# Two bf16 products ahead of each expert tile of a graph network's first layer

## The edit

Before the three products of each step, TensorE streams 512 columns of the sorting flags (bf16, already in SBUF) twice against 128 columns of the same flags, into the bank p_s, which nobody reads by then. The wait for `placed` makes sure that VectorE has read p_s first.

```diff
+                flags = S.hot_hi.rearrange("p t h -> p (t h)")
+
+                def keep_streaming():
+                    for _ in range(2):
+                        pe.matmul(p_s[:, :], flags[:, 0:P], flags[:, 0:512], start=True, stop=True)
+
+                pe.wait_ge(placed, 1)
                 for i in range(ET + 2):
+                    keep_streaming()
                     if i < ET:
                         turn_rows(i)
                     if 1 <= i <= ET:
```

## The program it belongs to

```python
idx = jnp.argmax(logits, axis=-1)                 # one of E = 32 experts, D = 256, H = 64
w1t = jnp.take(W1, idx, axis=0)
h = jax.nn.relu(jnp.einsum('nd,ndh->nh', xf, w1t) + jnp.take(b1, idx, axis=0))
w2t = jnp.take(W2, idx, axis=0)
out = jax.nn.relu(jnp.einsum('nh,nhd->nd', h, w2t) + jnp.take(b2, idx, axis=0))
```

## Baseline

| what | value |
| --- | --- |
| time, median of 3 runs | 3182.31 us (3182.11 to 3183.93) |
| profiled execution, its own time | 3188.52 us |
| span of its profile | 3186.8 us |
| granted TensorE clock, mean of the span | 0.621 |
| TensorE busy / weight loads | 1576.2 us (49%) / 1086.7 us (34%) |
| VectorE, ScalarE, GpSimd busy | 1790.8, 1021.1, 1830.3 us |

### Its profile

The page is one execution under the profiler, slowest core; times in us unless marked ns, Lnnn a source line. Parts: engine busy times, 40 slices in busy tenths (PEclk is TensorE's granted clock), DMA queues, the critical chain, the costliest instruction groups (busy, mean ns, idle before and its releaser), DMA issues. The chain is left out here.

```text
span 3186.8 us, 25796 instructions
## 1 busy us (share of the span) xinstructions
PE 1576.2 (49%) x6453; PEld 1086.7 (34%) x6453; DVE 1790.8 (56%) x3968; ACT 1021.1 (32%) x3006; POOL 1830.3 (57%) x1848
## 2 busy tenths in 40 slices
PE   5773466316494584833333333332019299960082
PEld 4332344215263243512222222222015187750062
DVE  6666677665542424626999999999632710000825
ACT  3443233301121111005776677667101122220031
POOL 3777557763763463777777777777240047777020
PEclk8776567555555697555555555555555589985596
DMA  7765446623553241107888888888310011111011
GB/s 243 249 205 183 134 149 217 197 73 115 163 168 118 65 151 56 61 2 221 273 278 279 275 274 277 281 275 274 127 24 0 15 40 10 9 10 9 0 53 40
DMA packets 188973, 445.52 MB, mean 140 GB/s; under 512 B 47511, under 2 KB 105153, under 8 KB 181743
## 3 DMA queue, kind: packets, MB, share of 16 engines
q0 software_dynamic: 96800, 241.68, 26.5%
q1 hardware_dynamic: 82461, 193.54, 16.6%
q10 hardware_dynamic: 9586, 8.93, 0.9%
HBM read 289.25 MB, written 164.89 MB: 143 GB/s over the span
## 5 line engine op out<-in xcount | busy, mean ns | idle before, releaser
L356 POOL DMA_INDIRECT f_rows<-s_table,graph_src x416 | 427.8, 1028 | 215.3 <-issue 106.1
L1791 POOL DMA_INDIRECT ae_kv<-s_keys_values,graph_src x416 | 400.7, 963 | 131.0 <-issue 111.6
L1848 ACT ACTIVATE ae_kv<-ae_kv,ae_arg 128x64 f32<-128x64 f32 x1664 | 402.6, 333 | 1.7
L1360 POOL DMA_INDIRECT s_sorted<-sort_z_record,sort_z_place_i x260 | 272.2, 1047 | 131.5 <-issue 77.4
L2220 POOL DMA_INDIRECT a_ring<-s_gat,a_ring_i x281 | 266.9, 950 | 98.2 <-issue 84.0
L1806 PE MATMUL ae_p_t<-ae_types_bf,ae_pick 52*64 52x512 bf16 x104 | 65.5, 630 | 515.7 <-ACT ae_hotT L1833 453.1
L697 DVE SCALAR_TENSOR_TENSOR f_sums<-f_sums,graph_keep,f_rows 128x256 f32<-128x256 f32 x416 | 201.9, 485 | 170.2 <-ACT f_rows L545 159.0
L1796 POOL DMA_INDIRECT ae_pair<-s_queries,graph_pair_row x208 | 199.4, 959 | 63.4 <-issue 63.4
L1820 PE MATMUL ae_p_r<-ae_rel,ae_hotT 64*128 64x64 f32 x832 | 190.7, 421 | 76.3 <-ACT ae_hotT L1835 76.3
L545 ACT ACTIVATE f_rows<-f_rows,edge_w 128x256 f32<-128x256 f32 x416 | 175.2, 496 | 134.5 <-DMA f_rows<-s_table,graph_src 134.5
L1820 PEld LDWEIGHTS ae_p_r<-ae_rel,ae_hotT 64*128 64x128 f32 x832 | 181.2, 327 | 102.1 <-ACT ae_hotT L1835 101.7
(11 more groups left out here) (608 smaller groups left out, 3534.1 us busy)
## 6 DMA issues: line engine op xcount, KB each, us to landing
s_sums<-f_sums SPq DMA_DIRECT2D x104, 512.0 KB, 3.0
s_sums<-ae_sums SPq DMA_DIRECT2D x52, 1024.0 KB, 5.6
sort_z_row<-in_edge_row SPq DMA_DIRECT2D x20, 832.0 KB, 4.8
s_queries<-in_x SPq DMA_DIRECT2D x3, 3200.0 KB, 13.2
s_slots<-e_rows SPq DMA_DIRECT2D x14, 512.0 KB, 13.4
e_rows<-s_slots SPq DMA_DIRECT2D x14, 512.0 KB, 4.0
s_outs<-e_made_y ACTq DMA_DIRECT2D x14, 512.0 KB
f_rows<-s_table,graph_src POOLq DMA_INDIRECT x416, 3.1
```

Source lines behind the costliest of these rows:

```text
L356: pool.indirect_dma_start(out=rows[:, n % WR, j, :], out_offset=None, in_=io["table"], in_offset=bass.IndirectOffsetOnAxis(ap=S.src[:, t:t ...
L1360: pool.indirect_dma_start(out=io["sorted"], out_offset=bass.IndirectOffsetOnAxis(ap=self.place_i[:, n, j:j + 1], axis=0), in_=self.record[ ...
L1791: pool.indirect_dma_start(out=kv[:, n % AR, j, :], out_offset=None, in_=io["keys_values"], in_offset=bass.IndirectOffsetOnAxis(ap=S.src[:, ...
L1848: ins = a.activation(part, part, ACT.Copy, scale=arg[:, n % 2, h, j + 1:j + 2])
```

## Measured

New time over old: 0.9923, so faster.

The changed kernel takes 3156.76 us (median of 20 runs, 3143.94 to 3177.03), the kernel before 3182.41 us (median of 20 runs beside them, 3163.25 to 3186.50). The ratio is 0.9923, with a 95% interval of 0.9906 to 0.9939: about 25 us faster. The profiled execution took 3144.74 us, with a span of 3143.0 us, so it is one of the fastest and shows the change at its best.

The account below looks back on a forecast made before the run. TensorE was taken to bound the first layer's expert loop. 0.65 us less on 50 warm tiles, minus a few cold ones and VectorE waits, made about 32 us less: 3150 us, range 3142 to 3234 us.

Parts of the forecast that it names:

- What bounds the loop, and the path to the end: First layer's expert loop: TensorE is busy 20.00 of 20.00 us; GpSimd's gather waits 58.88 us for the last store.
- Whether the clock rises: Expert loop: added products over all 128 rows may lift TensorE's clock from 0.50; close to even, chance of faster 0.53.
- the other outcome: Expert loop: clock stays at 0.50, 56 tiles add 49 us, giving 3231 us; chance of slower 0.43.
- The price of a failure: Expert loop at clock 0.50: the two added products cost every tile 0.87 us.
- the losses: Expert loop: a few cold tiles and a few waits for VectorE's sorting steps, taken off the gain; not sized separately.
- The tile at full clock: Expert loop: half of 2.63 + 0.9 plus unhalved gaps, some 1.95 us, 0.65 us less on 50 warm tiles.

## Review

### Why the prediction was right, and where its steps missed

**The cause.** The change makes the kernel faster because the two products raise TensorE's granted clock in the expert loop from 0.50 (1.2 GHz) to 1.00 (2.4 GHz), keep it there for most of the loop (109 and 99 us in two traces) and, in one of these traces, bring it back where it was lost. A tile goes from 2.63 to 1.86 us although it has 0.43 us more to do, and the loop from 155.4 to 120.5 us in the profiled pair. The kernel went from 3182.41 to 3156.76 us, ratio 0.9923 (0.9906 to 0.9939). The control with the same two products over one row of the flags instead of 128 kept TensorE busy for 211.93 of 212.00 us at 0.50 all the way and took 3247.68 us.

**What bounds the loop, and the path to the end: right.** The forecast was that TensorE bounds the loop and that all behind it moves with the loop's end. In the changed kernel TensorE was busy for 93.31 of 98.00 us at full clock; the rest is nearly all waits for weights. The first gather moved from 999.72 to 960.29 us; what follows it took 2187.1 us before and 2182.7 after.

**Whether the clock rises: right, but the odds were too low.** The forecast took the rise for close to even, because 65-row and 64-column products stay in the loop, and put the other outcome at 3231 us. The clock rose in both traces of the changed kernel, and none of its 20 executions took over 3177.03 us. With the first 8 steps left without the products the kernel took 3153.92 us, and in its trace the steady mix raised the clock by itself, 31 us after it had been lost. The price of a failure was sized rightly, 0.87 us a tile: in the stretches of 0.50 the changed kernel took 3.48 us a tile against 2.63, which is 0.85 more.

**The term that was mis-sized.** The forecast was 32 us less and 3150 us; the medians differ by 25.7 us. The term is that of the losses (a few cold tiles and a few waits for VectorE's sorting steps). Three things were in the difference:

- The tile at full clock was taken as 1.95 us and is 1.86. That alone would have made the gain larger: 0.77 us on each warm tile. The forecast reckoned with 0.65, although 2.63 less its own 1.95 is 0.68.
- The losses were put at some 4 us (6 of the 56 tiles at 0.65 us). By 56 tiles at 0.77 us, 43 us, less what the loop gave, they were about 8 us in one trace of the changed kernel (loop 34.9 us shorter) and 17 us in the other (loop 129.0 instead of 155.4 us). They were laid to VectorE, for which TensorE waits in neither of the two. They come from the weights: at 1.86 us a tile their transfers don't keep up, and TensorE stands 4.6 us for them in one trace and 4.1 us in the other, in waits of up to 2.39 us. Such a wait can also take the clock away: after the one of 2.39 us it fell to 0.50, the last 21 us of the loop ran at 3.48 us a tile, and this execution took 3155.46 us against the 3143.94 of the fastest. With four added products a tile is slow enough for the transfers; TensorE never waited for them, the clock was 1.00 to the end, and the executions lay within 11.7 us of one another instead of 33, at a dearer 3164.46 us. The Trainium skill, page "TensorE: Matmul & The Clock Gate", section "HAM oscillation — how this bites in real kernels", describes the pattern of transfers that starve TensorE until its clock is taken back and the next burst starts slow; the 2.39 us wait and the 0.50 behind it agree with that, though here the burst behind the wait still ran at 1.00 for its first 1.3 us.
- The kernel before was taken as always at 0.50. It is not: a second trace of it, at 3169.26 us, rose in the first steps of its loop, just before the first product of the outputs, had full clock for 27 us with tiles of 1.43 us, lost it at a wait of 2.90 us for weights and stayed at 0.50 for the remaining 103 us. 3 of its first 20 and 7 of 29 further executions took less than 3170 us; those 7 had a mean granted clock of 0.624 or 0.625, the other 22 of 0.617 to 0.622. Part of the gain was thus there already in some executions, and one trace didn't show it. It hardly moves the median, though: without those 3 the 20 would have one of 3183.14 instead of 3182.41 us.

So the forecast came as near as it did partly by two errors that offset each other, a warm tile that was too dear and losses that were too small. Its range, 3142 to 3234 us, took in both a rise and no rise, so that the time lies in it says little.

**Rise and hold.** With the added products in the first 8 steps alone the kernel took 3165.62 us, ratio 0.9959 (0.9943 to 0.9976) to the kernel before: in its trace it had the clock for 38 us, lost it at waits for weights and had nothing to bring it back in 90 us. All its 12 executions have a mean granted clock of 0.623 or more, which only 7 of 29 have without the products; so the products of the first steps make the early rise surer, as far as times and mean clocks can show it. With the products from step 8 on alone the kernel took 3153.92 us, ratio 0.9945 (0.9922 to 0.9969), no different from the full change within the scatter. The products of the later steps, behind which the clock came back, are probably worth more than those of the first, as 7 of these 12 executions were faster than every one of the other 12; but the two intervals overlap. How much falls to each can't be said closer, as single executions also scatter outside the loop, over some 9 us ahead of it and 10 us behind it.

**What stays open.** That the number of rows decides is borne out by the one-row control and by a later loop of the kernel with one-row bias products (10.00 of 10.00 us busy at 0.50). But one-row products also leave larger gaps where the row count changes, 3.78 us a tile against 3.48, so gaps may have a part in it. It isn't shown either whether the products hold the clock, once it is up, by their own work or by slowing the tile: without them a tile of 1.43 us outran the weights and the clock fell, with them one of 1.86 us had its first wait for weights 70 us after the rise. It wasn't tried whether loading the weights further ahead would take the waits and the falls away at two products a tile.

### What to carry to other kernels

A TensorE loop that is busy almost without a gap (151.11 of 152.00 us here) can sit at half clock for its whole length; look at the granted clock of the stretch, not at the busy share. Products over all 128 rows, from data that is at hand into a bank that nobody reads, can be worth their time there: 0.85 us a tile at the low clock, 0.43 us at the high one, for 1.2 us less in the tile's own work. Before adding them, check that the transfers keep up with the faster tile, since a single wait (1.58 to 2.90 us here) can take the clock away again, and take more than one trace where single executions scatter by more than the effect.

### What the runs showed of the hardware that was not expected

- In one trace of the kernel before the clock rose in the first 4 us of the loop without any added product (3 of 20 and 7 of 29 of its executions took under 3170 us, as this one did), and the same loop's steady mix, busy 102.97 of 103.00 us, did not raise it again.
- With two added products per step the clock came back after 3 us in one trace (lost at 942 us) and after 31 us in another (lost at 890, back at 921 us), and in a third, lost at 941.5 us, not in the 21 us that were left, with the same mix of products.
- Full clock outlasted waits of 1.36 us in one loop and of 1.23 and 1.00 us, 3 us apart, in another. It fell 0.7 to 1.6 us after the end of waits of 1.58, 2.13, 2.39 and 2.90 us, with TensorE busy again or nearly so, and in the loop without later products 2.4 us after one of 1.42 us, right behind a further one of 0.70 us.
- Two 512-column products over one row between products of other row counts made a step 3.78 us long, over 128 rows 3.48 us, at the same clock.
